# Self-attention: probabilities turned in 32x32 blocks by VectorE, values copied to four quarters of the partitions, weighing on 32-row by 64-column tiles

**Profiler page.** One profiled execution on the slowest core, in us unless ns is written; L12 is line 12 of the kernel. 1 busy time (PEld: TensorE's weight loads), 2 busy tenths in 40 slices (PEclk: granted clock), 3 DMA queues, 4 the chain that ended last, 5 costly groups with the idle time before them and its releaser, 6 DMA issues. The chain is left out here.

```text
span 2148.3 us, 34798 instructions
## 1 busy us (share of the span) xinstructions
PE 1968.9 (92%) x11274; PEld 1370.3 (64%) x11275; DVE 1267.8 (59%) x2375; ACT 999.6 (47%) x2063; POOL 388.1 (18%) x585
## 2 busy tenths in 40 slices
PE   6999999999999999999999998999999832999997
PEld 5766766666666666666666665666777621667665
DVE  5666666666666665666665664666667630455553
ACT  4656656655655655665565664243333310112211
POOL 0000010000010000001000000343434334233332
PEclk9999999999999999999999999999999966999999
DMA  7112121211221211211221111121111045401110
GB/s 228 43 38 62 48 56 45 60 41 37 68 61 37 68 41 37 68 46 51 57 53 37 47 51 69 49 81 68 50 49 49 1 185 211 129 28 34 33 32 17
DMA packets 84235, 132.49 MB, mean 62 GB/s; under 512 B 7592, under 2 KB 51959, under 8 KB 83928
## 3 DMA queue, kind: packets, MB, share of 16 engines
q1 hardware_dynamic: 78616, 112.79, 18.0%
q0 software_dynamic: 5280, 13.80, 2.0%
q10 hardware_dynamic: 288, 5.24, 0.6%
HBM read 67.68 MB, written 31.49 MB: 46 GB/s over the span
## 5 line engine op out<-in xcount | busy, mean ns | idle before, releaser
L399 ACT ACTIVATE prob<-S,nmax 128x640 f32<-128x640 f32 (+7 forms) x512 | 378.8, 740 | 271.4 <-DVE nmax L469 267.5
L469 DVE TENSOR_REDUCE nmax<-S 128x1 f32<-128x640 f32 (+7 forms) x512 | 383.6, 754 | 130.0 <-PE S L310 122.9
L322 PE MATMUL TP<-ident,prob 128*128 128x128 f32 x2304 | 343.6, 276 | 0.9 <-ACT x2r L408 0.7
L308 PE MATMUL S<-k,qs 128*128 128x512 f32 (+2 forms) x768 | 307.1, 400 | 34.6 <-ACT prob L399 31.2
L308 PEld LDWEIGHTS S<-k,qs 128*128 128x128 f32 x768 | 144.8, 189 | 184.4 <-ACT prob L399 91.2
L309 PE MATMUL S<-k,qs 128*128 128x512 f32 (+2 forms) x768 | 261.1, 348 | 0.0
L322 PEld LDWEIGHTS TP<-ident,prob 128*128 128x128 f32 x2304 | 247.3, 142 | 7.4 <-ACT prob L399 0.9
L218 POOL CAST wh<-wraw 128x256 fp32r<-128x256 f32 x62 | 26.1, 421 | 1113.8 <-DMA wraw<-in_attn_W_qkv 1113.8
L352 PE MATMUL OP<-x2r,v 128*64 128x512 f32 (+3 forms) x1024 | 220.0, 531 | 0.0
L408 ACT ACTIVATE x2r<-TP 128x512 f32<-128x512 f32 x256 | 152.6, 596 | 144.2 <-PE TP L322 144.2
L454 DVE SCALAR_TENSOR_TENSOR k<-PR,k 64x512 fp32r<-64x512 f32 x126 | 86.8, 689 | 139.2 <-ACT k L393 137.2
(11 more groups left out here) (177 smaller groups left out, 2878.5 us busy)
## 6 DMA issues: line engine op xcount, KB each, us to landing
k<-k SPq DMA_DIRECT2D x128, 256.0 KB, 4.3
attention_t<-ob SPq DMA_DIRECT2D x64, 256.0 KB, 2.0
ot<-attention_t SPq DMA_DIRECT2D x8, 2048.0 KB, 8.3
w<-in_ffn_W SPq DMA_DIRECT2D x16, 1024.0 KB, 9.9
wraw<-in_attn_W_qkv SPq DMA_DIRECT2D x64, 192.0 KB, 4.2
sorted_rows<-zero SPq DMA_DIRECT2D x1, 5148.0 KB, 19.4
x2r<-sorted_rows POOLq DMA_DIRECT2D x39, 132.0 KB, 2.4
xf<-in_xT SPq DMA_DIRECT2D x8, 512.0 KB, 3.8
```

The costliest lines, as they stand in the source:

```text
L308: pe.matmul(S[s % 2][:, cols], q, k2[:, par, h, cols], start=True, stop=False)
L322: mm = pe.transpose(TP[bank][:, (j - j0) * P:(j - j0 + 1) * P], prob[:, s % 4, j * P:(j + 1) * P], ident[:, :])
L399: act.activation(prob[:, s % 4, 0:(t + 1) * P], S[s % 2][:, 0:(t + 1) * P], ACT.Exp, bias=nmax[:, s % 2:s % 2 + 1], accum_out=sums[:, par, ...
L469: dve.tensor_reduce(nmax[:, s % 2:s % 2 + 1], S[s % 2][:, 0:(t + 1) * P], AX.X, ALU.max, negate=True).then_inc(max_ready, 1)
```

**Timings so far.**

| | before |
|---|---|
| median of 3 runs | 2149.85 us (2148.31 to 2151.32) |
| profiled execution, its own time | 2148.31 us |
| its span | 2148.3 us |
| PE busy | 1968.9 us (92%) |
| PEld busy | 1370.3 us (64%) |
| DVE busy | 1267.8 us (59%) |
| ACT busy | 999.6 us (47%) |
| POOL busy | 388.1 us (18%) |
| PE busy from 400 to 1000 us (600 us) | 579.16 us |
| PE instructions | 11274 |

**Task.**

```python
def _L0_attn_ref(inputs, W_qkv, W_out):        # b, l = 4, 1024; H, D = 16, 64
    qkv = inputs @ W_qkv
    q, k, v = jnp.split(qkv, 3, axis=-1)       # each reshaped to (b, l, H, D)
    score = jnp.einsum('bihd,bjhd->bijh', q, k) / D ** 0.5
    mask = jnp.tril(jnp.ones((l, l)))[None, :, :, None]
    masked_score = score * mask + 1e+30 * (mask - 1.0)
    wmat = jax.nn.softmax(masked_score, axis=2)
    out = jnp.einsum('bijh,bjhd->bihd', wmat, v).reshape(b, l, H * D)
    return out @ W_out
...
x = _layernorm(x + _L0_attn_ref(x, L0_attn_W_qkv, L0_attn_W_out), axis=-1)
x = _layernorm(x + _L0_xattn_ref(x, ctx_1024, ...), axis=-1)
x = _layernorm(x + _L0_ffn_ref(x, ...), axis=-1)
```

**Change tried.** The probabilities are normalised by GpSimd in place (`shares`), then turned by VectorE in 32x32 blocks in SBUF (`turn`); a turned block stands on the quarter of the partitions that its queries had. So that every quarter of the partitions holds every key's values, 16 DMAs a round copy the values to four quarters (`spread_values`). The weighing multiplies 32 rows of values by up to 128 columns, on eight tiles of TensorE, each row quarter into a PSUM bank of its own. The scores use the low and high parts in three products, with each head on its 64 rows, without stacking and swap; the scores of both heads of a query tile are computed together. ScalarE now copies out the values and the outputs; VectorE computes reciprocals for each query tile. The order of all engines is written anew.

```diff
+            def spread_values(k, par):
+                sp.wait_ge(v_ready, 2 * k + 2)
+                for q in range(4):
+                    for a in range(4):
+                        sp.dma_start(vrep[32 * a:32 * a + 32, par, q],
+                                     v[32 * q:32 * q + 32]).then_inc(v_in, 16)
...
+            def shares(n, t):                              # GpSimd
+                for h in range(2):
+                    if h == 0:
+                        pool.wait_ge(inv_ready, 8 * n + t + 1)
+                        pool.sem_inc(passed, 1)
+                    at = prob[:, h, PROB_AT[t]:PROB_AT[t] + (t + 1) * P]
+                    pool.tensor_scalar(at, at, inv[:, t, h:h + 1], None, ALU.mult).then_inc(pn_ready, 1)
...
+            def scores(n, par, t):                         # TensorE
...
+                wait(pe, p_ready, 16 * n + (0 if t < 2 else 2 * t - 2 if t < 4 else 2 * t))
...
+                    for i, (q, k) in enumerate(((ql, kh), (qh, kl), (qh, kh))):
+                        for h in range(2):
+                            rows = slice(h * D, h * D + D)
+                            pe.matmul(S[h][:, at], q[rows, par, t * P:(t + 1) * P], k[rows, par, keys],
+                                      start=(i == 0), stop=(i == 2))
+                for part in range(2):
+                    for h in range(2):
+                        rows = slice(h * D, h * D + D)
+                        mm = pe.matmul(S[h][:, base + t * P:base + (t + 1) * P], identq[rows, part], maskq[rows, part],
+                                       start=False, stop=True, skip_group_check=True)
+                        if part == 1:
+                            mm.then_inc(s_ready, 1)
...
-            def transposes(n, s, fresh=False):
...
-            def spread(n, par, c, last=False):
...
+            def weigh(n, par, c, tiles):
+                for k in tiles:
+                    first = max(k - 4 * c, 0)
+                    for q in range(4):
+                        for a in range(4):
+                            rows = slice(32 * a, 32 * a + 32)
+                            for h in range(2):
+                                mm = pe.matmul(O[h * D:(h + 1) * D, a, first * 32:P],
+                                               vrep[rows, par, q, k, h * D:(h + 1) * D],
+                                               turned[c][rows, h, k, q, first:, :].rearrange("p t j -> p (t j)"),
+                                               start=(k == 0 and q == 0), stop=(k == 4 * c + 3 and q == 3))
...
+            def iteration(n, par, first, last):            # TensorE
+                if first:
+                    pe.wait_ge(split0, 4)
+                project(n, par, K1)
+                project(n, par, Q1)
+                scores(n, par, 2)
+                scores(n, par, 3)
+                if not first:
+                    pe.wait_ge(x_ready, 16 * n)
+                    pe.wait_ge(v_ready, 2 * n + 2)
+                    pe.wait_ge(lo_ready, 4 * n + 4)
+                    weigh(n - 1, 1 - par, 1, range(0, 4))
+                scores(n, par, 4)
+                if not first:
+                    weigh(n - 1, 1 - par, 1, range(4, 8))
+                scores(n, par, 5)
+                pe.wait_ge(x_ready, 16 * n + 8)
+                pe.wait_ge(v_in, 256 * n + 256)
...
+                weigh(n, par, 0, range(0, 4))
+                scores(n, par, 6)
+                if not last:
...
+                    project(n + 1, 1 - par, K0)
...
+                    project(n + 1, 1 - par, Q0)
+                scores(n, par, 7)
+                if not last:
+                    project(n + 1, 1 - par, V0)
+                    project(n + 1, 1 - par, V1)
+                    scores(n + 1, 1 - par, 0)
+                    scores(n + 1, 1 - par, 1)
...
+            def inverse(n, t):                             # VectorE
+                dve.wait_ge(p_ready, 16 * n + 2 * t + 2)
+                dve.reciprocal(inv[:, t], sums[:, t]).then_inc(inv_ready, 1)
+
+            def turn(n, t, h):
+                dve.wait_ge(pn_ready, 16 * n + 2 * t + h + 1)
+                if t % 4 == 0 and h == 0:
+                    wait(dve, o_ready, 2 * n - 1 + t // 4)
+                dve.transpose(turned[t // 4][:, h, 0:t + 1, :, t % 4, :],
+                              prob[:, h, PROB_AT[t]:PROB_AT[t] + (t + 1) * P]
+                              .rearrange("p (k b j) -> p k b j", b=4, j=32)).then_inc(x_ready, 1)
```

More of the change, by code:

```diff
@@ L67, in self_attention @@
         wl = sb("wl", [P, 2, KT, 2, P], F32R)
[L68 to L79, removed]
+        qh = sb("qh", [P, 2, L], F32R)
+        ql = sb("ql", [P, 2, L], F32R)
+        kh = sb("kh", [P, 2, L], F32R)
+        kl = sb("kl", [P, 2, L], F32R)
+        v = sb("v", [P, LT, P])
+        vrep = sb("vrep", [P, 2, 4, LT, P])
+        prob = sb("prob", [P, 2, 1920])
+        turned = [sb("turned0", [P, 2, 4, 4, 4, 32]),
+                  x2r[:, :, :].rearrange("p t n -> p (t n)")[:, 0:8192]
+                  .rearrange("p (h k b t j) -> p h k b t j", h=2, k=LT, b=4, t=4)]
+        nmax = sb("nmax", [P, LT, 2])
+        sums = sb("sums", [P, LT, 2])
+        inv = sb("inv", [P, LT, 2])
         ob = sb("ob", [P, 2, 512])
-        ident = sb("ident", [P, P])
-        identb = sb("identb", [P, P], BF16)
-        maskb = sb("maskb", [P, P], BF16)
+        identq = sb("identq", [P, 2, P], BF16)
+        maskq = sb("maskq", [P, 2, P], BF16)
         S = [ctx.enter_context(nc.psum_tensor(f"S{i}", [P, L], F32)) for i in range(2)]
[L85 to L90, removed]
+        O = ctx.enter_context(nc.psum_tensor("O", [P, 4, 512], F32))
+        BANK = (0, 1, 2, 3, 0, 1)
         zero = sb("zero", [P, ROW])
@@ L123, in self_attention, with wait @@
         wv = w_qkv.rearrange("(kt p) (three c) -> p kt three c", p=P, three=3)
+        def wait(eng, signal, count):
+            if not (isinstance(count, int) and count <= 0):
+                eng.wait_ge(signal, count)
         def load_w(eng, par, pair):
@@ L133, in load_x @@
                              xT[:, :, bass.ds(b * L + c * 512, 512)]).then_inc(x_in[c], 16)
[L135 to L141, removed]
             def store(n, c, count):
@@ L169, in batch @@
                     n = b * PAIRS + n8
+                    if not (last and n8 >= PAIRS - 2):
+                        sp.wait_ge(lo_ready, 4 * n + 4)
+                        load_w(sp, n8 % 2, (n8 + 2) % PAIRS)
                     if not (first and n8 == 0):
                         store(n - 1, 1, 2 * n)
+                    store(n, 0, 2 * n + 1)
                     if not (last and n8 == PAIRS - 1):
[L173 to L182, removed]
+                        spread_values(n + 1, (n8 + 1) % 2)
+                    if n8 == PAIRS - 2 and not last:
+                        for c in range(2):
+                            load_x(b + 1, c)
             batch(0, True, False)
@@ L222, in split_in_two @@
                     ins.then_inc(last, 1)
[L224 to L232, removed]
-                            pool.sem_inc(passed, 1)
[L234 to L240, removed]
@@ L242, in _, with split_w, split_x @@
-            batch(0)
-            with pool.Fori(1, B) as b:
-                batch(b)
+            def split_w(par, qk, last):
+                split_in_two(wh[:, par, :, qk, :], wl[:, par, :, qk, :], wraw[:, par, :, qk, :], last)
+            def split_x(b, c, count):
+                pool.wait_ge(x_in[c], 16 * b + 16)
+                pool.wait_ge(lo_ready, count)
+                pool.sem_inc(passed, 1)
+                cols = slice(c * 512, (c + 1) * 512)
+                split_in_two(xh[:, :, cols], xl[:, :, cols], xf[:, :, cols], split)
@@ new lines, in shares, with batch @@
+            def shares(n, t):
+                for h in range(2):
+                    if h == 0:
+                        pool.wait_ge(inv_ready, 8 * n + t + 1)
+                        pool.sem_inc(passed, 1)
+                    at = prob[:, h, PROB_AT[t]:PROB_AT[t] + (t + 1) * P]
+                    pool.tensor_scalar(at, at, inv[:, t, h:h + 1], None, ALU.mult).then_inc(pn_ready, 1)
+            def batch(b, last):
+                step.start((2 * PAIRS + 2) * b)
+                for n8 in range(PAIRS):
+                    n = b * PAIRS + n8
+                    par = (n8 + 1) % 2
+                    for t in range(LT):
+                        shares(n, t)
+                        if last and n8 == PAIRS - 1:
+                            continue
+                        new_batch = n8 == PAIRS - 1
+                        if t == 1:
+                            pool.wait_ge(w_in[par], 128 * b + 32 * ((n8 + 1) // 2 + 1))
+                            pool.sem_inc(passed, 1)
+                        if t == 1 or t == 2:
+                            split_w(par, 2 - t, None if new_batch else split)
+                        if new_batch and (t == 3 or t == 4):
```

(253 more changed lines are left out.)

127 lines of the change are left out of this document (39 added, 88 removed).

**Predicted.** TensorE was taken to set the pace in self-attention, 40.7 us a round; about 1 us more work and 2 us more pauses, summed as about 2.8 us times 32, or 90 us slower, gave 2240 us, range 2000 to 2470.

**Outcome.** Run time went up by 4.7%.

The changed kernel takes 2246.23 us (median of 4 runs, 2240.61 to 2269.39), the kernel before 2149.26 us beside it: a ratio of 1.047, interval 1.042 to 1.052, so 97 us slower.

What follows compares the result with a forecast made beforehand.

Steps and rivals of the forecast that it cites:

- TensorE's work grows by about 1 us: Self-attention, per round: 20 us of TensorE work removed, 21.5 us of small weighing products added, about 1 us more.
- What was taken away: TensorE per round: transposes some 8 us, reciprocal spreading about 1, old weighing about 9.4, scores 2 less; together 20 us.
- What came: Weighing as 384 small products, 768 records and as many weight loads: 28 ns a record, 21.5 us a round.
- counter-case: Weighing: eight small tiles overlap loads and streams fully, 15 ns a record, 11.5 us, about 1,960 us; chance of faster 0.38.
- its two widths: Old weighing records at 512 and 128 columns; their slope was taken to give about 54 ns streaming at 128 columns.
- the 48 records of the old weighing: Weighing on two column halves, removed from TensorE: about 9.4 us a round, interpolated over all widths.
- Pauses grow by 2 us: TensorE's waits per round: slow GpSimd normalising, VectorE turning and scores waiting for both heads' exponentials add 2 us.
- The chain that was foreseen: Last query tile passes exponential, reciprocal, GpSimd and VectorE before its weighing; part of the 2 us more a round.

**Why the time was forecast well and the reasons were not.**

The forecast was 2240 us, slower by 90 us; measured were 2246.23 us, slower by 97 us. The direction and the size were right, but two of the terms were wrong and cancelled, so that the total came so close is luck. A round was to gain 1 us of work and 2 us of pauses; it lost 5.9 us of work and gained 8.4 us of pauses.

**The main cause: TensorE waits for its instructions to be fetched.** With 768 weighing records a round (a matmul of 32-bit floats leaves two) and as many weight loads the loop's program no longer stays at hand: the instruction queue moves 4.39 MB where the kernel before moved 0.48 MB, and TensorE stands still for 6.6 us of a 43.3 us round on nothing but issue. Executing as many weighing instructions from loops, with a quarter of them in the program, took 2094.89 us: 151 us less than the change and 55 us less than the kernel before. TensorE was busy as long there (33.8 us a round) and idle 4.8 us, where it was 9.7. So the fetch turns a gain into a loss. The Trainium skill (Runtime: NRT & Kernel Launch, section Instruction fetch mechanics) gives TensorE room for 2048 instructions, refilled in blocks of 256. The trace agrees on the blocks (16 KB packets, and 128 records with their loads from one pause to the next). An estimate from that page bears on the room too: 225 packets in 28.4 rounds are some 2,000 instructions a round, 4,000 in the loop's body of two, and this was fetched on every pass; a form with matmuls four times as wide, with 576 records and their loads fewer a round, holds some 1,750, and it was not; the form with inner loops has about as many in its program. No run narrows the limit between the two. The page also says that this fetch is hidden behind the time instructions take to issue; here it isn't, by the 6.6 us of pauses a round.

**"TensorE's work grows by about 1 us": this step failed.** Its busy time fell from 39.4 to 33.5 us a round. What was taken away came out as foreseen: 20 us forecast, 19.5 by the difference (13.6 new, and 5.9 less in all). What came was mis-sized: a record on the eight tiles was put at 28 ns, 21.5 us a round; the weighing was busy 13.6 us a round (436.7 us for 24,576 records), 17.8 ns a record. At a granted clock of 1.00 it was 15 ns (128 in 1.89 us), the figure of the prediction's own counter-case, in which the eight tiles overlap fully. Even with the pauses on issue inside the weighing a record averages 24.5 ns (436.7 and 166.0 us); only the worst stretches, 128 records every 4.0 us, reach 31 ns. The clock was not in the sum: the 256 records behind a wait of 4.18 us took 6.33 us, 24.7 ns each, with the clock at 0.50 and then 0.75.

Three of the prediction's sums do not come out of its own numbers. By the slope between its two widths (232 ns at 512 columns, 92 ns at 128) streaming 128 columns is 47 ns and not 54, and the 48 records of the old weighing are 8.9 us and not 9.4; its counter-case, 10 us a round under the forecast, is about 1920 us and not 1960. None of them changes the direction.

**"Pauses grow by 2 us": this step failed too, by a factor of four.** They grew from 1.4 to 9.7 us a round. The chain that was foreseen, last query tile to exponential, reciprocal, GpSimd, VectorE and weighing, is 2.8 us of it, near what was forecast. The fetch, 6.6 us, was not in the sum at all, though the page before had the row that invites the question: an instruction queue at 0.5 MB, beside a change that triples TensorE's instructions.

**Small tiles or copies as the cost: not so.** With a third of the columns and all instructions the kernel took 2286.49 us, no less than the 2246.23 us with all columns (the granted clock was lower, 0.75 and not 0.90 from 400 to 1240 us, so streaming is not priced by this run alone); with the same columns in a quarter of the instructions it took 2063.04 us. With the copies of the values cut to an eighth of their bytes it took 2245.19 us.

**The chain over GpSimd is the second limit, and each hides the other.** Normalising only 32 columns of each tile took 2181.57 us, 65 us less; a quarter of the weighing instructions took 2063.04 us, 183 us less; both together took 1780.93 us, 465 us less. Alone, the first loses time again to instruction pauses (6.6 to 8.1 us a round), which fits a fetch that had run ahead while TensorE waited: behind a wait of 4.18 us 256 records ran without a pause, between pauses on issue 128. The second loses time again to a longer wait for the last tile (2.8 to 4.9 us a round) and to a granted clock of 0.90, where it is 1.00 with both. These three kernels leave out part of the weighing or of the normalising, so they price the limits and are no versions of the layer.

Open: what a program that stays at hand would bring with the mathematics unchanged was not tried. In the form with inner loops one key block is repeated and the last stretches have 96 columns throughout. That is more than their mean of 80 in the change, so fewer columns do not explain its 151 us, and its busy time is the same; what the repeated block is worth is not shown.

**What to carry to other kernels.**

Count the instructions of a loop's body on the busiest engine before splitting its work into smaller pieces, and look at the bytes of the instruction queue: when they rise from what loading the program once takes to a part on every pass of the loop, pauses on "issue" after a fixed number of records are the fetch. Where two limits fill each other's idle time, remove both in one run before pricing either. A total that comes out right is no support for its terms: compare busy and idle time by round.

**What the runs showed of the hardware that was not expected.**

- In the loop of the changed kernel a new block of 16 KB came to TensorE no faster than one in about 3.3 us (the shortest time between two packets of the instruction queue from 400 to 1240 us is 3.27 us, the median 3.82 us), while a packet itself took about 1 us. With the copies' bytes cut to an eighth the shortest was 3.12 us and the median 3.76 us.
- Eight tiles of 32 rows by 64 columns do run side by side: 15 ns a record of 128 columns with its weight load, where two tiles of 128 rows took 92 ns in the kernel before (four records in 0.37 us). A record there does the work of four here, so the same product fell from 92 to 59 ns. At a granted clock of 1.00 a record of 32 columns took 11.8 ns (182 in 2.15 us) and one of 512 columns 57.7 ns (64 in 3.69 us). The Trainium skill (TensorEngine Tiling (Array Packing), section Instruction Overhead) speaks of an overhead of about 60 cycles a matmul, an estimate of 25 ns at 2.4 GHz; with eight tiles at once the measured 15 ns from one record to the next are below it.
- After a wait of 4.18 us the granted clock was 0.50, that is 1.2 GHz, and after one of 1.35 us it was 1.00; but after a pause of 2.14 us it was 0.54 (windows of TensorE alone: start:end, length, busy, granted clock, DMA):

```profile
718.14:721.00 2.86, 2.86 (x182) 1.00 0.94 209
...
731.39:732.90 1.51, 1.51 (x92) 0.54 0.06 11
...
760.94:764.00 3.06, 3.06 (x116) 0.50 0.67 149
764.00:767.30 3.30, 3.21 (x158) 0.75 0.46 130
```

- With a third of the columns and as many instructions the granted clock from 400 to 1240 us was 0.75, not 0.90, though TensorE's busy time was almost the same (648.73 and 650.77 us).
- VectorE turned 128x1024 in 32x32 blocks in 1.25 us; GpSimd's multiplication of the same columns took 2.8 us (5.67 us for two).
